# A layer's wait split by blocks, first loads reordered, and text columns' fp16 parts spread over two slots

## What was changed

Four things. (1) TensorE's second layer of the last step waits for each of the six blocks of `ghi` and `glo` ahead of that block's products, in place of all six at the start. (2) SyncE issues the first loads in another order: the first `xa` ahead of the token bias, the first `xb` ahead of the first text columns, the third `xa` ahead of the left-over rows' store, and the third `xb` (pair 2) ahead of the left-over rows that wait for that store, and of the fifth `xa`. (3) VectorE normalises text column groups 1 to 4 in slot 1, not groups 1 and 2 in slot 1 and 3 and 4 in slot 2. (4) ScalarE converts these groups' high parts in slot 2 and their other fp16 parts in slot 3, not all in slot 2.

```diff
--- before.py
+++ after.py
@@ -416,10 +416,10 @@
                 part = slice(2 * k, 2 * k + 2)
                 eng.dma_start(wtok_sb[:, part, :], wtok[:, part, :]).then_inc(ld_first[k], 16)
                 eng.dma_start(xl_sb[:, part, :], xl[:, part, :]).then_inc(ld_first[k], 16)
+            eng.dma_start(xa_sb[:, 0], xa[0]).then_inc(ld_xa[0], 16)
             eng.dma_start(btok_sb[:, :], btok).then_inc(ld_btok, 16)
-            eng.dma_start(xa_sb[:, 0], xa[0]).then_inc(ld_xa[0], 16)
+            eng.dma_start(xb_sb[:, 0], xb[0]).then_inc(ld_xb[0], 16)
             eng.dma_start(hc[:, C_FIRST, :], txtc[:, C_FIRST, :]).then_inc(ld_hc[0], 16)
-            eng.dma_start(xb_sb[:, 0], xb[0]).then_inc(ld_xb[0], 16)
 
             def load_text(k):
 
@@ -432,19 +432,21 @@
             eng.dma_start(xa_sb[:, 1], xa[1]).then_inc(ld_xa[1], 16)
             eng.dma_start(xb_sb[:, 1], xb[1]).then_inc(ld_xb[1], 16)
 
+            eng.dma_start(xa_sb[:, 2], xa[2]).then_inc(ld_xa[2], 16)
             eng.wait_ge(left_ready, 1)
             for n in range(2):
                 p = slice(HB * (1 - n), HB * (1 - n) + NL)
                 eng.dma_start(h[p, 2 * n + 1, :], left_sb[NL * n:NL * n + NL, :]).then_inc(ld_left_own[n], 16)
             eng.dma_start(left.rearrange("b n d -> (b n) d"), left_sb[:, :]).then_inc(st_left, 16)
-            eng.dma_start(xa_sb[:, 2], xa[2]).then_inc(ld_xa[2], 16)
             eng.dma_start(xa_sb[:, 3], xa[3]).then_inc(ld_xa[3], 16)
 
-            eng.wait_ge(st_left, 16)
-            for odd in range(2):
-                p = slice(HB * (1 - odd), HB * (1 - odd) + NL)
-                eng.dma_start(h[p, 2 * (2 + odd) + 1:2 * NB:4, :],
-                              left[2 + odd:NB:2].rearrange("n r d -> r n d")).then_inc(ld_left, 16)
+            def load_left():
+
+                eng.wait_ge(st_left, 16)
+                for odd in range(2):
+                    p = slice(HB * (1 - odd), HB * (1 - odd) + NL)
+                    eng.dma_start(h[p, 2 * (2 + odd) + 1:2 * NB:4, :],
+                                  left[2 + odd:NB:2].rearrange("n r d -> r n d")).then_inc(ld_left, 16)
 
             def turn(n):
 
@@ -493,17 +495,26 @@
                 eng.dma_start_transpose(xt2[:, b, 0:3 * n, :],
                                         v2[:, b, 0:n, :].rearrange("p k w -> p (k w)")).then_inc(xt2_there[b], 16)
 
+            def load_single(i):
+                if valid(i + 8, NB):
+
+                    eng.wait_ge(toka_done, i + 5)
+                    eng.dma_start(xa_sb[:, i % 4], xa[i + 8]).then_inc(ld_xa[i % 4], 16)
+
+            def load_pair(p):
+                if valid(p + 2, NP):
+
+                    eng.wait_ge(tokb_done, p + 1)
+                    eng.dma_start(xb_sb[:, p % 2], xb[p + 2]).then_inc(ld_xb[p % 2], 16)
+
             def slot(i):
                 turn(i + 3)
-                if valid(i + 8, NB):
-
-                    eng.wait_ge(toka_done, i + 5)
-                    eng.dma_start(xa_sb[:, i % 4], xa[i + 8]).then_inc(ld_xa[i % 4], 16)
-                p = {-4: 0, -3: 1, -1: 2}.get(i, (i + 4) // 2 if i > 0 and i % 2 == 0 else NP)
-                if valid(p + 2, NP):
-
-                    eng.wait_ge(tokb_done, p + 1)
-                    eng.dma_start(xb_sb[:, p % 2], xb[p + 2]).then_inc(ld_xb[p % 2], 16)
+                if i == -4:
+                    load_pair(0)
+                    load_left()
+                load_single(i)
+                if i > -4:
+                    load_pair({-3: 1, -1: 2}.get(i, (i + 4) // 2 if i > 0 and i % 2 == 0 else NP))
                 if i in mid_slot:
                     mid_slot[i]()
                 if i in (14, 18):
@@ -819,8 +830,9 @@
                 if not valid(s, last_step):
                     return
                 n, m = tiles(s)
-                eng.wait_ge(ghi_ready, KH * (s + 1))
-                eng.wait_ge(glo_ready, KH * (s + 1))
+                if s < N_STEP:
+                    eng.wait_ge(ghi_ready, KH * (s + 1))
+                    eng.wait_ge(glo_ready, KH * (s + 1))
                 if s == 0:
                     eng.wait_ge(w_high, 4)
                     eng.wait_ge(w_low, 4)
@@ -831,6 +843,9 @@
                 for k in range(n):
                     out = sums(s, k)[0:m, D * (k % 2):D * (k % 2) + D]
                     for q in range(KH):
+                        if s == N_STEP and k == 0:
+                            eng.wait_ge(ghi_ready, KH * s + q + 1)
+                            eng.wait_ge(glo_ready, KH * s + q + 1)
                         hi, lo = ghi[:, b, q, m * k:m * k + m], glo[:, b, q, m * k:m * k + m]
                         eng.matmul(out, hi, w2hi[:, q, :], start=(q == 0), stop=False)
                         eng.matmul(out, hi, w2lo[:, q, :], start=False, stop=False)
@@ -926,6 +941,9 @@
                 g = (C_FIRST, C_REST)[k]
                 eng.wait_ge(c_norm, (1, NC)[k])
                 eng.copy(vcp[:, g, HI:HALF], xc32[:, g, :]).then_inc(c_hi, 1)
+
+            def other_c(k):
+                g = (C_FIRST, C_REST)[k]
                 eng.activation(vcp[:, g, HALF:LO], xc32[:, g, 128:D], ACT.Copy, scale=0.5).then_inc(c_hi, 1)
                 eng.copy(vcp[:, g, HI2:VW], xc32[:, g, 128:D]).then_inc(c_hi, 1)
 
@@ -994,7 +1012,7 @@
                     eng.wait_ge(xt2_there[b], 16 * (n // 2))
                 eng.copy(v2[0:m, b, 0:k, 0:D], x2[0:m, b, 0:k, :]).then_inc(v2hi_ready, 1)
 
-            mid_slot = {2: lambda: high_c(1), 10: lambda: scale_weights(0), 11: lambda: high_weights(0),
+            mid_slot = {2: lambda: high_c(1), 3: lambda: other_c(1), 10: lambda: scale_weights(0), 11: lambda: high_weights(0),
                         12: lambda: scale_weights(1), 13: lambda: high_rows(0), 14: lambda: high_weights(1),
                         15: lambda: scale_weights(2), 16: lambda: high_weights(2), 17: lambda: scale_weights(3),
                         18: lambda: high_rows(1), 19: lambda: high_weights(3), 22: lambda: high_rows(2),
@@ -1003,6 +1021,7 @@
             def slot(i):
                 if i == -4:
                     high_c(0)
+                    other_c(0)
                 high_parts(i + 3)
                 if i in mid_slot:
                     mid_slot[i]()
@@ -1450,8 +1469,8 @@
                 weight_scales()
                 moments(0, 0)
 
-            mid_slot = {-1: lambda: statistics_c(1, 3), 0: lambda: statistics_c(3, NC), 1: lambda: normalise_c(1, 3),
-                        2: lambda: normalise_c(3, NC), 4: lambda: keep_c(1, 3),
+            mid_slot = {-1: lambda: statistics_c(1, 3), 0: lambda: statistics_c(3, NC), 1: lambda: normalise_c(1, NC),
+                        4: lambda: keep_c(1, 3),
                         5: lambda: keep_c(3, NC), PEAK_SLOT: weight_tops}
             before_slot = {4 + k: lambda k=k: weight_maxima(k) for k in range(4)}
             for s in range(4):
```

More of the change, by code:

```diff
@@ L494, in turn2 @@
                                         v2[:, b, 0:n, :].rearrange("p k w -> p (k w)")).then_inc(xt2_there[b], 16)
-            def slot(i):
-                turn(i + 3)
+            def load_single(i):
                 if valid(i + 8, NB):
@@ L506, in slot @@
                     eng.dma_start(xb_sb[:, p % 2], xb[p + 2]).then_inc(ld_xb[p % 2], 16)
+            def slot(i):
+                turn(i + 3)
+                if i == -4:
[4 more added lines that the diff above has]
+                    load_pair({-3: 1, -1: 2}.get(i, (i + 4) // 2 if i > 0 and i % 2 == 0 else NP))
                 if i in mid_slot:
```

## The program it belongs to

```python
def tok(x, W, b):            # 16x16 patches: 196 tokens of 768, to 192
    return jnp.einsum('bnp,ep->bne', patches(x), W) + b
def attn(x):                 # causal, keys = queries = values
    s = jnp.einsum('bsd,btd->bst', x, x) / jnp.sqrt(192.0)
    return jnp.einsum('bst,btd->bsd', softmax(where(causal, s, NEG)), x)
def ffn(x):                  # 6 class tokens by routed experts, the rest:
    patch_out = gelu(x[:, 6:] @ fc1_w.T + fc1_b) @ fc2_w.T + fc2_b
    return concatenate([routed(x[:, :6]), patch_out], axis=1)
h = concatenate([tok(x, W, b), txt], axis=1)
h = h + attn(layernorm(h))
h = h + ffn(layernorm(h))
```

## The kernel as it stood

| what | value |
|---|---|
| median of 3 runs | 417.6 us (417.33 to 419.68) |
| profiled execution: its time | 418.5 us |
| profiled execution: its span | 416.7 us |
| TensorE (PE) busy | 403.1 us, 97% |
| VectorE (DVE) busy | 322.8 us, 77% |
| ScalarE (ACT) busy | 256.1 us, 61% |
| GpSimd (POOL) busy | 177.4 us, 43% |
| chain that ended last, by engine | PE 76%, DVE 8%, POOL 5%, ACT 4%, DMA 3% |

### Profiler output for the unedited kernel

How to read it: one execution, slowest core, us unless ns; L and a number is a source line. 1 busy time by engine, 2 the same in 40 slices (tenths; PEclk the granted TensorE clock), 3 DMA queues, 4 the chain that set the end, 5 groups by cost and what they waited for, 6 DMA issues and landing times.

```text
span 416.7 us, 9844 instructions
## 1 busy us (share of the span) xinstructions
PE 403.1 (97%) x3673; PEld 337.7 (81%) x3673; DVE 322.8 (77%) x874; ACT 256.1 (61%) x491; POOL 177.4 (43%) x256
## 2 busy tenths in 40 slices
PE   7989899999999999989999999999999999999995
PEld 6979899999999999864777766778667876977775
DVE  0577698889798978746799998999989888863542
ACT  1233544466556664579766875678988887384560
POOL 3246434255666465660065544464353533521000
PEclk9999999999999999999999999999999999999999
DMA  7997898776969864313875763335434754113012
GB/s 221 259 299 206 217 223 203 179 191 178 231 172 205 189 180 103 67 40 96 219 229 130 215 214 108 101 86 78 77 56 158 168 134 78 40 37 77 2 58 69
DMA packets 83772, 60.33 MB, mean 145 GB/s; under 512 B 67090, under 2 KB 73270, under 8 KB 83725
## 3 DMA queue, kind: packets, MB, share of 16 engines
q1 hardware_dynamic: 83725, 59.71, 57.1%
HBM read 35.63 MB, written 7.94 MB: 105 GB/s over the span
## 4 chain that ended last, share of the span: by engine, by line
PE 76%; DVE 8%; POOL 5%; ACT 4%; DMA 3%; issue 3%; SPq 1%; DVEq 0%; POOLq 0%; ACTq 0%
PE bank L607 12%; PE bank L835 8%; PE bank L837 8%; PE bank L836 8%; PE bank L811 5%; PE bank L815 5%; PE bank L814 5%; PE bank L813 5%; PE bank L812 5%; PE bank L899 2%; PE bank L665 2%; PE bank L668 2%; DMA xb_sb<-in_xb 2%; DVE x L1340 2%; PE bank L667 1%
## 5 line engine op out<-in xcount | busy, mean ns | idle before, releaser
L1496 DVE SCALAR_TENSOR_TENSOR glo<-g,up,ghi 128x512 f16<-128x512 f32 (+1 forms) x102 | 80.1, 806 | 31.7 <-ACT ghi L1032 31.6
L835 PE MATMUL bank<-w2hi,ghi 128*128 128x192 f16 (+1 forms) x408 | 100.4, 246 | 1.7 <-DVE h L1508 1.7
L836 PE MATMUL bank<-w2lo,ghi 128*128 128x192 f16 (+1 forms) x408 | 100.4, 246 | 0.0
L837 PE MATMUL bank<-w2hi,glo 128*128 128x192 f16 (+1 forms) x408 | 100.4, 246 | 0.0
L1023 ACT ACTIVATE g<-bank,b_sb,down 128x512 f32<-128x512 f32 (+1 forms) x102 | 79.2, 786 | 28.7 <-PE bank L815 24.9
L1032 ACT ACTIVATE ghi<-g,up 128x512 f16<-128x512 f32 (+1 forms) x102 | 74.1, 731 | 0.0
L607 PE MATMUL bank<-wtok_sb,xa_sb 128*128 128x192 f32 x384 | 69.2, 330 | 0.9 <-DMA xa_sb<-in_xa 0.9
L607 PEld LDWEIGHTS bank<-wtok_sb,xa_sb 128*128 128x128 f32 x384 | 61.8, 190 | 1.2 <-DMA xa_sb<-in_xa 1.2
L1168 POOL TENSOR_TENSOR v<-x,v 128x384 f16<-128x384 f32 x32 | 27.7, 865 | 67.2 <-ACT v L968 67.2
L968 ACT CAST v<-x 128x384 f16<-128x384 f32 x32 | 16.4, 513 | 58.9 <-DVE x L1340 58.9
L835 PEld LDWEIGHTS bank<-w2hi,ghi 128*128 128x128 f16 (+1 forms) x408 | 40.8, 100 | 3.7 <-issue 1.9
(11 more groups left out here) (215 smaller groups left out, 938.2 us busy)
## 6 DMA issues: line engine op xcount, KB each, us to landing
xa_sb<-in_xa SPq DMA_DIRECT2D x32, 384.0 KB, 3.6
xb_sb<-in_xb SPq DMA_DIRECT2D x16, 384.0 KB, 4.6
out_ab<-h SPq DMA_DIRECT2D x15, 384.0 KB
wmax<-in_ain SPq DMA_DIRECT2D x5, 768.0 KB, 6.9
aout_sb<-in_aout SPq DMA_DIRECT2D x5, 576.0 KB, 5.5
raw<-in_ain SPq DMA_DIRECT2D x3, 768.0 KB, 5.3
wst<-in_ain SPq DMA_DIRECT2D x2, 768.0 KB, 5.3
h<-in_txtb SPq DMA_DIRECT2D x16, 90.0 KB, 4.0
```

The costliest lines, as they stand in the source:

```text
L835: eng.matmul(out, hi, w2hi[:, q, :], start=(q == 0), stop=False)
L836: eng.matmul(out, hi, w2lo[:, q, :], start=False, stop=False)
L837: mm = eng.matmul(out, lo, w2hi[:, q, :], start=False, stop=(q == KH - 1))
L1496: eng.scalar_tensor_tensor(glo[:, s % 2, q, 0:N], g32[:, u % 4, 0:N], up[:, 3:4], ghi[:, s % 2, q, 0:N], ALU.mult, ALU.subtract).then_inc( ...
```

## Measured

Run time stayed within half a per cent, down by 0.39%.

The changed kernel takes 417.08 us (median of 19 runs, 416.25 to 418.34); the kernel before, run beside it 19 times, takes 418.69 us. The ratio is 0.9961, with a 95% interval of 0.9949 to 0.9972: 1.6 us less (1.2 to 2.1), where 2.5 us less was forecast. The forecast started from 417.6 us, the median of the three runs there were then, so the changes are compared here and not the times. The profiled execution of the changed kernel took 417.79 us, 0.7 us above its median, with a span of 416.0 us (416.7 us before), so the traces are read for where waits lie, and the times for how much they weigh.

What follows compares the result with a forecast made beforehand. The prediction took TensorE, busy nearly throughout, to bound the span. Layer, loads and text columns summed as 0 + 1.0 + 1.5 = 2.5 us, so 417.6 - 2.5 = 415.1 us, range 413.2 to 417.4.

Steps and rivals of the forecast that it cites:

- The layer's wait: Last step's second layer: may start on its first block, but still waits for the step before's sums; 0 us gained.
- The text columns: TensorE's wait for ScalarE's exponents after the late normalisation and fp16 copy: all 1.5 us counted as gained.
- The loads: First loads: TensorE's waits for first patches and pair loads shrink; 1.0 us counted of 2.3 us, VectorE's slack being short.
- 0.61 us of idle time: VectorE's idle stretch in the earlier slot, claimed to mostly absorb the 0.56 us of extra normalisation.
- 1.69 us that the forecast read as conversions: ScalarE's conversions between its fp16 copy and the exponents near 43.36 us; part was to move to the next slot.
- TensorE would no longer wait for pair 2: First loads: pair 2 waits only for products freeing its buffer, so leaves earlier; its 1.9 us wait taken as gone.
- the wait for the first patches: Start of TensorE's work: a 0.9 us wait for the first patches, estimated to shrink by about 0.4 us.
- VectorE's short slack: VectorE had only 1.36 us of slack when the first exponents came, limiting what earlier loads could give.
- its strongest way to a slower time: First slots: later bias and left-over rows stop VectorE's queue some 3 us; time near 418.1 us; no separate chance given.

## Afterwards

### Why the direction was right and the size was not

The main cause: the new order of the first loads takes back what the earlier load of pair 2 (the third load of patches by pairs of images) gives. Alone that order made the kernel 1.8 us slower (0.9 to 2.7; 1.2 us among the runs with a granted clock of 1.0), while the load of pair 2 ahead of the left-over rows alone made it 1.3 us faster (0.7 to 2.0), and the two together changed it by 0.0 us (0.8 less to 0.6 more). What is left of the measured 1.6 us is in the main the text columns' part (all groups normalised by VectorE in one slot, converted by ScalarE over two), 1.2 us alone (0.5 to 1.8). So the direction came out as forecast, as this part gave about what it was counted for, and the loads' part, 1.0 of the 2.5 us forecast, gave nothing.

- **The layer's wait, forecast at 0 us: borne out by the trace.** Waiting block by block was to give nothing, as another wait ends later. The second layer of the last step still waits 1.6 us for the sums of the step before (1.7 us before the change). The last low parts of `glo` end at 401.28 + 1.34 = 402.62 us, and those sums at 406.15 + 0.73 = 406.88 us. It was not tried alone.
- **The text columns, forecast at 1.5 us: right within the interval.** Alone, they gave 1.2 us. The forecast that VectorE's extra normalisations would fall into its 0.61 us of idle time was wrong. That idle stretch lies behind the low parts of image 2, on which TensorE waits, and the normalisations lie ahead of them: TensorE waited 0.41 us there with this part alone, and 0.94 us in the changed kernel, where VectorE was later already and had waited 0.98 us for text rows (0.31 us with this part alone). Still the move pays: with the normalisation split over two slots again the gain over the kernel before fell from 1.6 to 0.6 us, with TensorE waiting 1.1 us for the exponents again. And of the 1.69 us that the forecast read as conversions, 0.22 us is ScalarE's copy of attention results, `ac`; those moved to the next slot are 0.70 us.
- **The loads, forecast at 1.0 us: this step failed, they gave 0.0 us alone.** That TensorE would no longer wait for pair 2 was right: 1.9 us before, none in any of the seven profiles with that load moved up. That the wait for the first patches would shrink was not steady: 0.9 us before, 0.3 us in the changed kernel, 1.2 us with the loads' part alone. The forecast set off 1.3 us of it for VectorE's short slack and the left-over rows of the third image, and took VectorE's own start as fixed. But the left-over rows of the first image, which VectorE's in-order queue needs first, moved too, behind the bias and the third patches. VectorE's first normalisation went from 15.39 to 16.57 us, and each later one with it (image 1 from 19.36 to 20.53 us, image 2 from 22.98 to 24.16 us), so its slack of 1.36 us was spent where TensorE's tokens came earlier. One profile each is a rough measure of this delay: the first normalisation lay at 16.01 to 17.35 us in the five profiles with the third patches ahead of those rows, and at 15.39 to 16.05 us in the five with them behind. The forecast had this delay only as its strongest way to a slower time, and there at some 3 us.
- **Which load holds VectorE.** In every profile with the third patches (384 KB) issued ahead of the left-over rows, VectorE waits for those rows in the first slot, 0.7 to 1.5 us; in every one with them behind, it does not. In the changed kernel the copy of 3 KB for the first image took 5.04 us from issue to landing, with the 384 KB issued 2.5 us ahead of it. With the third patches put back alone, that copy took at most 3.8 us, the wait went, the first normalisation was at 15.95 us, and the time was 2.3 us under the kernel before (1.5 to 3.1). With the bias put back alone, VectorE waited for the rows all the same, its first normalisation was at 17.26 us, and the time was 0.6 us under the kernel before (0 to 1.2). The Trainium skill's page "DMA: Bandwidth & Descriptors", section "Queues, rings and completion order", says that each DMA engine consumes the descriptors of a ring in ring order. By that, small copies wait behind a large load issued ahead of them on the same queue, and the traces agree: 5.04 us with the load ahead, at most 3.8 us with it behind.
- **What stays open.** With all of the first loads in the old order and the rest as changed, the kernel was 2.0 us under the kernel before (1.3 to 2.6), and the changed kernel's 1.6 us (1.2 to 2.1) overlaps with that: the loss is shown for the loads' part by itself, and its size in the whole change is not settled. Columns and pair load alone sum to 2.5 us; whether they overlap by half a microsecond, and how much of the 1.8 us each of the first loads carries, the intervals do not tell. The one profile of the first loads' order alone came from its fastest run and shows only part of its loss.

### What to carry to other kernels

When a load is moved up, list every consumer of what it now stands ahead of, down to copies of a few KB, and follow the in-order engine that waits for them first: here 384 KB moved up held 3 KB that VectorE needed to start. A wait that the profile shows on the busiest engine can be worth less than its length when the engine next in line has little slack: here the load of pair 2, moved alone, gave 1.3 us of a wait of 1.9 us, with 1.36 us of slack. So read that engine's own start time as well as its idle time. And idle time takes up added work only if the work that others wait for lies behind it: 0.61 us of idle behind the low parts gave no room ahead of them.

### What the runs showed that was not expected

- The wait of 1.9 us for pair 2, on which the forecast's largest load term rests, is not in every execution. In the kernel before, that load took 8.16 us from issue to landing; with the text columns' part alone, all loads issued in the same order, it took at most 6.0 us (issued at 15.60, TensorE's products without a wait at 21.60 us) and TensorE did not wait. In the same way TensorE waited 0.9 to 1.2 us for the first patches in four profiles with the bias ahead of them, and 2.1 us in a fifth, whose loads differ only behind those patches. Single profiles of such a stretch show which wait there is, not its mean.
- Where pair 2 was loaded behind the left-over rows, 14 of 91 runs had a mean granted TensorE clock of 0.995 or 0.996, and took 418.6 to 422.2 us; where it was loaded ahead of them, none of 81 was below 0.999. None of these 14 was profiled, so what TensorE did there is not known.
- From VectorE's first normalisation to its first low parts the time is nearly fixed when nothing else is waited for: 27.27 - 16.57 = 10.70 us in the changed kernel, 28.07 - 17.35 = 10.72 us with the loads' part alone, 26.57 - 15.86 = 10.71 us with pair 2's load alone. A delay at the start is carried whole through three images of the chain between VectorE, GpSimd and ScalarE.
